# Context split and second-layer weight loads moved into the end of layer one's attention; a changed entry

## What was changed

The first two transfers, the layer-one weights `w0` and `b0`, are issued by ScalarE instead of by the queue that also loads the context, and two unused matmuls run in place of four. The four cuts of the context, each a ScalarE copy and a GpSimd subtraction, move from the feed-forward part of layer one to the end of its attention: ScalarE's copies go between its last weights and the wait for the attention's output, GpSimd's subtractions behind its last pair sum, and its layer-norm work (`norm_rstd(1, ...)`) behind those. The first two weight chunks of layer two are loaded once the 14th pair sum is done, which frees the staging memory. ScalarE splits the first two chunks at the second place of the feed-forward part, where two of the context's cuts were; the third place, which had two chunks, has none.

```diff
--- before.py
+++ after.py
@@ -280,8 +280,6 @@
 
         @block.sync
         def _(sp):
-            sp.dma_start(w0[:, :, :], a["w0"]).then_inc(sem("w0_in"), 16)
-            sp.dma_start(b0[:, :], a["b0"]).then_inc(sem("b0_in"), 16)
             for t in range(T):
                 sp.dma_start(ctxn[:, t, :], a["ctx"][t * P:(t + 1) * P, :]).then_inc(sem(f"ctx_in{t}"), 16)
             for h in range(T // 2):
@@ -310,10 +308,14 @@
                 for c in range(KD):
                     load(c, f.c0 + c, src[c])
 
-            def load_group(l, g, name):
-                for c in range(KD):
+            def load_group(l, g, name, chunks=range(CHUNKS)):
+                for c in chunks:
+                    if c >= KD:
+                        break
                     load(c, l.c0 + g * CHUNKS + c, a[name + "_qkv"][bass.ds(g, 1), c].rearrange("o p n -> (o p) n"))
                 for c in range(2):
+                    if KD + c not in chunks:
+                        continue
                     load(c, l.c0 + g * CHUNKS + KD + c,
                          a[name + "_o"][bass.ds(g, 1), :, c * STG:c * STG + l.o_cols(c)].rearrange("o p n -> (o p) n"))
 
@@ -331,12 +333,15 @@
                 if k < 2:
                     sp.wait_ge(sem("o_first"), k + 1)
                 else:
+                    sp.wait_ge(sem("pair"), 14)
+                    load_group(L1, 0, "l1", (0, 1))
                     sp.wait_ge(sem("o_last"), 1)
                 for t in range(T):
                     sp.dma_start(o_l0[32 * k:32 * k + 32, t, :], o_bh[bh_rows(t), 2 * k:2 * k + 2, :]).then_inc(sem(f"o_in{t}"), 16)
             sp.wait_ge(sem("x_l0"), T)
             sp.dma_start(Bf[:, :], a["f0_b"]).then_inc(sem("ff_in"), 16)
-            for g in range(0, L1.groups):
+            load_group(L1, 0, "l1", range(2, CHUNKS))
+            for g in range(1, L1.groups):
                 load_group(L1, g, "l1")
             load_experts(F1, a["f1_ar"])
             sp.wait_ge(sem("x_add"), L1.end)
@@ -397,7 +402,7 @@
                     pe.wait_ge(sem("v_ev" if m % 2 else "l0_ev"), m // 2 + 1)
 
                 pe.wait_ge(sem("zeros"), 1)
-                for k in range(4):
+                for k in range(2):
                     pe.matmul(ps["y"][:, :], dots[:, 0, 0:P], dots[:, 0, :], start=True, stop=True)
                 pe.wait_ge(sem("w0_in"), 16)
                 for m in range(2 * T):
@@ -769,6 +774,8 @@
         def _(act):
             prime(act, "act")
             act.sem_inc(sem("dots_ev"), 2)
+            act.dma_start(w0[:, :, :], a["w0"]).then_inc(sem("w0_in"), 16)
+            act.dma_start(b0[:, :], a["b0"]).then_inc(sem("b0_in"), 16)
 
             def copy(out, in_):
                 return act.activation(out, in_, ACT.Copy)
@@ -860,6 +867,10 @@
                         for d in range(4):
                             acc_out(d)
                     second_weights(w)
+                act.wait_ge(sem("e_sum"), W0)
+                act.wait_ge(sem("e_ps"), 2 * W0)
+                for c in range(KD):
+                    cut_ctx(c)
                 act.wait_ge(sem("o_last"), 2)
                 for t in range(T):
                     act.dma_start(o_l0[96:128, t, :], o_bh[bh_rows(t), 6:8, :]).then_inc(sem(f"o_in{t}"), 16)
@@ -1068,10 +1079,7 @@
                 if t < 2:
                     norm_x(1, t + 2)
             act.wait_ge(sem("x_l0"), T)
-            cuts = cuts_of(L1, (0, 0, 2, 2, 2))
-            cuts[0] = [lambda: cut_ctx(0), lambda: cut_ctx(1)]
-            cuts[1] = [lambda: cut_ctx(2), lambda: cut_ctx(3)]
-            experts(F0, 1, cuts)
+            experts(F0, 1, cuts_of(L1, (0, 2, 0, 2, 2)))
             attention(L1, F1, 2)
             experts(F1, 3, cuts_of(L2, (0, 2, 0, 2, 2)))
             attention(L2, F2, 4)
@@ -1209,8 +1217,6 @@
                     over_sum(0)
                     over_sum(1)
                 pair_sum(j)
-            norm_rstd(1, 0)
-            norm_rstd(1, 1)
 
             def cut_ctx(c):
                 pool.wait_ge(sem("ctx_hi"), c + 1)
@@ -1221,8 +1227,14 @@
                 for c in chunks:
                     cut_chunk(l, c, l.slot0)
 
-            for c in range(KD):
-                cut_ctx(c)
+            pool.wait_ge(sem("pv"), 2 * W0)
+            cut_ctx(0)
+            cut_ctx(1)
+            pool.wait_ge(sem("last_pair"), 2)
+            cut_ctx(2)
+            cut_ctx(3)
+            norm_rstd(1, 0)
+            norm_rstd(1, 1)
             cut_first(L1, (0, 1, 2, 3))
             norm_rstd(2, 0)
             cut_first(L1, (4,))
```

## The computation

```python
def reference(x, ctx_4096, ...):
    x = x + _L0_xattn_ref(_layernorm(x), ctx_4096, ...)   # windows of 16, 8 heads
    x = x + _L0_ffn_ref(_layernorm(x), A, B, Wr, br)      # 8 experts of rank 16, softmax gates
    x = x + _L1_xattn_ref(_layernorm(x), ctx_4096, ...)   # keys: context and latents, 16 heads of 96
    x = x + _L1_ffn_ref(_layernorm(x), ...)
    x = x + _L2_xattn_ref(_layernorm(x), ctx_4096, ...)
    x = x + _L2_ffn_ref(_layernorm(x), ...)
    x = x + _L3_xattn_ref(_layernorm(x), ctx_4096, ...)
    x = x + _L3_ffn_ref(_layernorm(x), ...)
    return x

def _L1_xattn_ref(latents, context, Wq, Wk, Wv, Wo):
    hidden = jnp.concatenate([context, latents], axis=1)
    q, k, v = latents @ Wq.T, hidden @ Wk.T, hidden @ Wv.T
    ...
```

## Where the time went without the edit

| what | value |
|---|---|
| median of three runs | 2029.01 us (2028.16 to 2031.01) |
| the profiled execution: its time, its span | 2028.04 us, 2026.2 us |
| TensorE (PE) busy | 1961.4 us, 97% |
| VectorE (DVE) busy | 1440.7 us, 71% |
| ScalarE (ACT) busy | 780.2 us, 39% |
| GpSimd (POOL) busy | 591.9 us, 29% |
| chain of waits that ended last | PE 84%, DVE 6%, POOL 4%, issue 3%, ACT 1% |

### Profiler output for the unedited kernel

How to read it: one execution, slowest core, us unless ns; L and a number is a source line. 1 busy time by engine, 2 the same in 40 slices (tenths; PEclk the granted TensorE clock), 3 DMA queues, 4 the chain that set the end, 5 groups by cost and what they waited for, 6 DMA issues and landing times.

```text
span 2026.2 us, 31371 instructions
## 1 busy us (share of the span) xinstructions
PE 1961.4 (97%) x11702; PEld 1654.8 (82%) x11702; DVE 1440.7 (71%) x2824; ACT 780.2 (39%) x1583; POOL 591.9 (29%) x389
## 2 busy tenths in 40 slices
PE   8797899999989999999999998999999999999999
PEld 2133799999868888888888886899999999998987
DVE  7998577777866676776666767566666767676785
ACT  2241533433453444444344333333333333333333
POOL 5895411110032232222222214222221313122212
PEclk9999999999999999999999999999999999999999
DMA  5102100100021011011011001010100101010001
GB/s 145 42 0 47 52 28 19 34 28 3 2 73 38 24 45 38 24 45 37 25 45 37 27 5 62 16 45 16 37 27 27 38 24 42 20 37 27 27 1 42
DMA packets 29765, 68.50 MB, mean 34 GB/s; under 512 B 6192, under 2 KB 7344, under 8 KB 29616
## 3 DMA queue, kind: packets, MB, share of 16 engines
q1 hardware_dynamic: 29232, 65.97, 10.6%
q10 hardware_dynamic: 384, 0.52, 0.1%
HBM read 60.13 MB, written 2.10 MB: 31 GB/s over the span
## 4 chain that ended last, share of the span: by engine, by line
PE 84%; DVE 6%; POOL 4%; issue 3%; ACT 1%; DMA 0%; DVEq 0%; POOLq 0%; ACTq 0%
PE ps_y L370 7%; PE ps_y L372 7%; PE ps_y L371 7%; PE ps_q L370 7%; PE ps_q L372 7%; PE ps_q L371 7%; PE ps_s L643 6%; PE ps_kv L372 6%; PE ps_kv L371 6%; PE ps_kv L370 6%; PE ps_qT L628 3%; POOL pv_prod L1199 3%; PE ps_oT L370 2%; PE ps_oT L372 2%; PE ps_oT L371 2%
## 5 line engine op out<-in xcount | busy, mean ns | idle before, releaser
L1141 POOL TENSOR_TENSOR rnorm<-meansq,mhalf 128x5 f32<-128x5 f32 (+1 forms) x128 | 159.2, 1244 | 959.1 <-DVE meansq L1548 959.1
L1544 DVE TENSOR_REDUCE sumsq<-squares 128x5 f32<-128x640 f32 (+1 forms) x128 | 113.5, 887 | 286.7 <-ACT squares L940 286.7
L370 PE MATMUL ps_kv<-wqkv_hi,hT_hi 128*128 128x256 f32 (+1 forms) x1024 | 287.1, 280 | 1.5 <-DVE qk_hat L1563 1.5
L774 ACT ACTIVATE oT_hi<-ps_oT 128x512 fp32r<-128x512 f32 (+2 forms) x256 | 117.9, 461 | 442.5 <-PE ps_oT L372 441.3
L372 PE MATMUL ps_kv<-wqkv_hi,hT_lo 128*128 128x256 f32 (+1 forms) x1024 | 287.3, 281 | 0.0
L371 PE MATMUL ps_kv<-wqkv_lo,hT_hi 128*128 128x256 f32 (+1 forms) x1024 | 286.9, 280 | 0.0
L370 PE MATMUL ps_y<-wo_hi,oT_hi 128*128 128x512 f32 x608 | 253.4, 417 | 3.3 <-DVE oT_lo L1267 3.2
L370 PE MATMUL ps_q<-wqkv_hi,hT_hi 128*128 128x512 f32 (+1 forms) x640 | 246.9, 386 | 0.0
L372 PE MATMUL ps_q<-wqkv_hi,hT_lo 128*128 128x512 f32 (+1 forms) x640 | 245.7, 384 | 0.0
L371 PE MATMUL ps_q<-wqkv_lo,hT_hi 128*128 128x512 f32 (+1 forms) x640 | 245.5, 384 | 0.0
L372 PE MATMUL ps_y<-wo_hi,oT_lo 128*128 128x512 f32 x608 | 240.6, 396 | 0.0
(11 more groups left out here) (317 smaller groups left out, 4147.3 us busy)
## 6 DMA issues: line engine op xcount, KB each, us to landing
stage<-in_l_qkv SPq DMA_DIRECT2D x64, 384.0 KB, 3.0
stage<-in_l_o SPq DMA_DIRECT2D x36, 512.0 KB, 3.7
stage<-in_l_qkv SPq DMA_DIRECT2D x16, 288.0 KB, 2.8
v_by_head<-v_padded SPq DMA_DIRECT2D x32, 66.0 KB, 2.3
ctxn<-in_ctx SPq DMA_DIRECT2D x8, 256.0 KB, 5.2
x<-in_x SPq DMA_DIRECT2D x4, 512.0 KB, 7.4
ctxT<-in_ctxT SPq DMA_DIRECT2D x1, 2048.0 KB, 7.9
out_x<-x SPq DMA_DIRECT2D x8, 256.0 KB, 2.0
```

What stands on the lines that cost most here:

```text
L370: pe.matmul(out, sh, mh, start=(k == 0), stop=False)
L774: return act.activation(out, in_, ACT.Copy)
L1141: pool.tensor_tensor(rs[:, 0:k], ms[:, 0:k], mhalf[:, 0:k], ALU.pow).then_inc(sem("rnorm"), 1)
L1544: dve.tensor_reduce(ss[:, 0:nq], sq[:, 0:nq * d].rearrange("p (h c) -> p h c", h=nq), AX.X, ALU.add)\
```

## Measured

The edit hardly moved the run time (-0.24%).

The changed kernel takes 2024.96 us in the median of 14 runs (2022.08 to 2029.41), beside 2029.57 us for the kernel before. The ratio is 0.9976 with a 95% interval of 0.9969 to 0.9984: 4.9 us less (3.2 to 6.3). One run of the kernel before took 6271.24 us, in a slow state, and is not in the ratio. The ratios here are formed from all the other runs of both kernels and are not the quotients of the medians, which differ by 4.6 us. On another chip the changed kernel took 2026.82 us beside 2029.66, ratio 0.9980 (0.9971 to 0.9990), which is 4.1 us less by the ratio and 2.8 by the medians.

What follows compares the result with a forecast made beforehand. The steady attention steps were taken as bound by TensorE and unchanged, so only the entry and layer one's end could move: 1.2 + 0.7 + 0.6 = 2.5 us, 2029.0 - 2.5 = 2026.5 us, range 2023.6 to 2028.6 us.

Steps and rivals of the forecast that it cites:

- the outcome that had 0.22: Whole kernel: faster by over 0.2%, chance 0.22, beside 0.72 for within 0.2% and 0.06 for slower.
- Term 1: Entry: two unused matmuls fewer start the projections some 2.7 us earlier, but at the slow pitch; 1.2 us kept.
- Term 2: End of layer one: an earlier weight chain gives 0.7 us, and VectorE freed from GpSimd's cuts gives 0.6 us.
- The 0.7 for the output weights: Layer two's first normalised tile, at 231.49 behind output-weight cuts, could follow its shift, ready at 230.78: 0.7 us.
- the 0.6 for what VectorE keeps: Layer one's end: the gate-logit subtraction, unblocked by GpSimd, falls from 1.10 to about 0.2 us; 0.6 of 0.9 counted.
- this hold: Layer one's end: GpSimd's cuts, falling a little later, may hold the gates themselves; so 0.6 of 0.9 us counted.
- The way to the other side: Entry: TensorE pauses before the context lands, all sixteen projections stay slow, some 6 us later, 2035 us; slower had 0.06.

## Looking back

### Why the prediction was right in direction and range, and too small in size

**What was forecast.** 2026.5 us, 2.5 us less than before: 1.2 for an earlier start of the entry, 0.7 for output weights that no longer hold layer two, 0.6 for VectorE operations that GpSimd no longer holds. Measured was a median of 2024.96 us and a ratio of 0.9976 (0.9969 to 0.9984), 4.9 us less, and on a second chip 0.9980 (0.9971 to 0.9990). The range of 2023.6 to 2028.6 us held it; the sum was about half of the measured gain. The chance of 0.72 for a time within 0.2% stood on that small sum: the measured 0.24% lies just outside, in the outcome that had 0.22, and the 0.20% of the second chip at its edge.

**The main cause.** The largest part that could be separated is the entry: TensorE reads its first real operands at 6.31 us in place of 8.88, because two of the four unused matmuls, which run on a zeroed tile ahead of the data, are gone. With nothing else changed than that, the kernel took 2027.48 us beside 2029.66, ratio 0.9988 (0.9977 to 0.9998), 2.4 us less by the ratio. With the weights on the other queue as well it was 0.9987 (0.9978 to 0.9996), 2.6 us. The second part, the context's cuts moved out of the feed-forward part and all else of the change but the entry, measured 0.9993 alone (0.9984 to 1.0002), 1.4 us less, which by itself can't be told from nothing; its place in the traces shows it, below. The two parts add up to 4.0 us, within the interval of the whole (3.2 to 6.3).

**Term 1, the entry: forecast 1.2 us, right in mechanism, too small.** The forecast said that the first real projections start earlier but run at the slow pitch of the unused passes, and kept 1.2 of 2.7 us without a row for that share. The first read came 2.57 us earlier, and the first normalised tile of layer one 1.25 us earlier in the pair of profiled executions; that this is so near 1.2 is in part luck. Between executions of the same entry the first normalised tile of layer one moves by about 1 us, since the pass at the slow pitch (0.86 us) becomes a fast one (0.43) at a moment that differs. A matmul here is two passes. Eight unused passes took 6.30 us in one trace of the old entry and 5.38 in another; behind four, the first real pair took anything from 1.02 to 1.91 us. The first tile begins at 22.17 and 21.25 us with the old entry and at 19.58 to 20.92 (mean 20.19) in six traces with two unused matmuls: 1.5 us (21.71 less 20.19). The stage behind, up to layer one's second normalisation, takes 176.57 and 176.13 us with the old entry and 175.25 to 175.65 in the six: some 0.8 us more that the forecast did not have. This extra stands in one row, the last 24 passes into `ps_acc`, first in the kernel before and then in that with two unused matmuls fewer and nothing else:

```profile
172.55 13.59 PE L454 MATMUL ps_acc<-pv_prod,ident 128*128 128x512 f32 x24 [5.42 <-POOL pv_prod L1199]
170.14 12.26 PE L454 MATMUL ps_acc<-pv_prod,ident 128*128 128x512 f32 x24 [2.44 <-POOL pv_prod L1199]
```

In the other trace of the old entry they took 13.11 us, and in all six of the new one 12.26 to 12.58 (in the profiled changed kernel in two rows, from 171.34 to 183.91); without them the stage takes 162.98 to 163.08 us in all eight. In the profile before, TensorE was granted 0.50 from 172 to 178 us, over these passes, after an idle of 5.42 us; but after an idle of 5.46 us in another trace they took 12.58, at 0.87 in that window. Why the low clock fell on them with the old entry is open: two traces against six do not show that the shift in time does it.

That the moment differs agrees with the Trainium skill, page "TensorE: Matmul & The Clock Gate", section "Part 1: The HAM clock gate", which says that the hardware lets the array run at 1.2 or 2.4 GHz by how busy it has been, and that its watch on that does not restart with the kernel. Here only the pitch shows it, 0.86 or 0.43 us a pass: the granted clock of the profile reads 1.00 in the rows of 0 to 9 us.

**Term 2, the end of layer one: forecast 0.7 + 0.6 us, measured about 0.75 in all.** From the fifth normalised tile of layer one to the first projection of layer two it took 27.62, 27.99 and 27.81 us in three traces with the old layer end, and 27.04, 27.04 and 27.07 in three with the new: 0.76 us. (The profiled changed kernel itself took 28.16, at a granted clock of 0.83 and 0.88 in that stretch.) The fifth tile, from which this is counted, before and after:

```profile
208.32 1.51 ACT L804 ACTIVATE xn<-x,ln_shift,ln_rstd 128x512 f32<-128x512 f32 x2
206.10 1.51 ACT L811 ACTIVATE xn<-x,ln_shift,ln_rstd 128x512 f32<-128x512 f32 x2
```

The 0.7 for the output weights came: the first normalised tile of layer two begins 23.07, 23.44 and 23.25 us behind the fifth tile with the old layer end, and 22.45 or 22.46 in four traces with the new, 0.8 us less. It no longer waits for output weights but for its shift, 2.42 us. The weights' load waits for GpSimd to have cut earlier chunks. Before, GpSimd first took two of the context's cuts and the load was issued 17.87 us behind the fifth tile; with those cuts gone it was issued 14.64 us behind it. GpSimd's two cuts and the load before, and the load after:

```profile
214.84 4.82 POOL L1097 TENSOR_TENSOR hT_lo<-ctxT,hT_hi 128x1024 fp32r<-128x1024 f32 x2 [4.31 <-ACT hT_hi L774]
226.19 1.70 SPq L307 DMA_DIRECT2D stage<-in_l_o  x2
220.74 1.70 SPq L305 DMA_DIRECT2D stage<-in_l_o  x2
```

The step that failed is the 0.6 for what VectorE keeps: it measured 0.04. The shift, which VectorE's work leads up to, is ready 22.45 or 22.46 us behind the fifth tile with the old layer end and 22.41 to 22.43 with the new. The subtraction of the gate logits did fall from 1.10 to 0.19 us, 0.9 us as priced, and two other small gate operations fell from 0.54 and 0.41 to 0.19 us; but the gates and the gated product rose from 0.19 and 0.69 to 0.53 and 1.84 us, because GpSimd's weight cuts now ran from 219.30 to 222.08 us over them. That is 1.5 us freed and 1.5 us lost. The forecast had named this hold and set it at 0.3.

With the weight cuts put back at their old place, the first tile of layer two still waited for its shift (0.78 us) and the ratio was 0.9979 (0.9970 to 0.9988), so the order of the cuts did not make the gain. With the two early weight chunks loaded late, the first cut and the first tile kept their place to 0.03 us: the early load is worth nothing here.

What holds VectorE agrees with the Trainium skill, page "SBUF — State Buffer", section "Who interferes with whom": a VectorE instruction with two inputs in SBUF (the on-chip memory) contends with a GpSimd instruction that reads SBUF, over ports that are locked for one of the two. The gated product, with two such inputs, ended 0.55 us behind GpSimd's cuts; the additions into `x` that read one operand from PSUM (the memory that TensorE writes) kept 0.67 to 0.69 us beside cuts.

**What the sum left out: the clock of the later stages.** At equal granted clock the changed kernel is 2.9 us faster (2030.8 against 2027.9 us at 0.992, 2027.9 against 2025.0 at 0.994), near the 1.5 + 0.8 + 0.75 from the traces, though the 0.8 is itself in part the clock of one stretch. The remaining 1 to 2 us go with a higher mean clock: 0.9937 in 25 runs of the changed kernel against 0.9922 in 54 runs of before, and 8 of the 25 at 0.996, where none of the 54 was. But 14 of the 25 ran where no clock of before was listed, on the second chip alone the means differ by 0.0008, and the two parts measured alone add up to 4.0 us, within the interval of the whole, so it is not shown that the change causes this remainder.

One place where the clock costs time is known: layer two's feed-forward, 564 to 582 us. In three traces TensorE is granted 0.50 for a whole window of 6 us there, and the time from layer two's first projection to the end is 1793.3 or 1793.4 us; in the five traces where the dip is shorter it is 1788.8 to 1790.4. The change doesn't touch that code. All three long dips are in traces of the changed kernel (two) or of that without the early load, so the profiles do not bear out that its shift in time keeps TensorE out of the dip; why 8 of its runs had the higher clock stays open.

**The way to the other side** that was named, a slow pitch through all sixteen projections and 2035 us, did not come: it ended within the first two real pairs in every trace. Nor do its 6 us follow from what it names: 0.43 us more for each of 32 passes (sixteen pairs) is 13.8 us of TensorE's time.

### What to carry to other kernels

Unused matmuls that are to bring TensorE to speed before the data arrives cost time when the data is there first: here two of four cost 2.57 us at the first real read and about 1.5 us behind it. Compare the read of the first real operand with the end of the last unused pass; if there is no idle between them, fewer may do, until the data or its weights come last. Work moved off a path should be followed to what it will now run beside; here GpSimd's cuts left three VectorE operations and landed on two others, so that VectorE's part of the stage ended 0.04 us earlier. Where single runs scatter by 3 us with the granted clock, compare stages by their lengths, and runs at equal clock, before a gain of 0.1% is put down to a part of a change.

### What the runs showed of the hardware

Executions of the same kernel differ in where TensorE is granted the lower clock: the changed kernel's runs lie at 2023.0 us with a mean clock of 0.996 and at 2027.9 with 0.992, a spread as large as the effect of the change. The profiled execution of the changed kernel, with 0.992, was longer than that of the kernel before with 0.994 (2029.41 against 2028.04 us), although over all runs it is 4.9 us faster.
